# Causal attention with the diagonal blocks trimmed, another order on TensorE, and the reciprocal on ScalarE

### What does this kernel compute?

```python
def _L0_attn_ref(x, Wq, bq, Wk, bk, Wv, bv, Wo, bo):
    Q, K, V = (proj(Wq, bq), proj(Wk, bk), proj(Wv, bv))
    scores = jnp.einsum('bhnd,bhmd->bhnm', Q, K) / jnp.sqrt(jnp.float32(dk))
    scores = scores + power_law_mask(N, DECAY_SCALE)[None, None]   # -inf for m > n
    attn = jax.nn.softmax(scores, axis=-1)
    out = jnp.einsum('bhnm,bhmd->bhnd', attn, V)
    ...
    return out @ Wo + bo
x = x + _L0_attn_ref(_layernorm(x), ...)
x = x + _L0_ffn_ref(_layernorm(x), ...)     # one 1024 x 1024 product, its weight built from G1, G2
```

### Which lines change?

Three things. The last four blocks of a chunk are cut to the columns on and below the diagonal: `no` is 0, 128, 256 and 384 of 512 in them, and 0 elsewhere. On TensorE, pv and pr of step k-2 come ahead of the scores of step k, whose own waits are dropped from the third step on. The reciprocal on VectorE becomes a logarithm and two half exponentials of its negative on ScalarE, and the product behind it is done in two halves.

```diff
 def emit_ST(k):
-    w = [(aE, ng)] + stp_wait[j]
+    no = max(0, 128 * mt - 512 * c)
+    w = ([(aE, ng)] + stp_wait[j]) if k < 2 else []
-        stP[j][:, 0:512],
+        stP[j][:, no:512],
...
-        QTs[0:64, pi * SEQ + c * 512:pi * SEQ + (c + 1) * 512],
+        QTs[0:64, pi * SEQ + c * 512 + no:pi * SEQ + (c + 1) * 512],
...
 def emit_exp(k):
-    s.activation(PTb[:, slot * 1024:slot * 1024 + 512],
-                 stP[j][:, 0:512], AF.Exp,
+    s.activation(PTb[:, slot * 1024 + no:slot * 1024 + 512],
+                 stP[j][:, no:512], AF.Exp,
...
 def emit_mult(k):
-        PTb[:, slot * 1024:slot * 1024 + 512],
-        decayS[:, off:off + 512]),
+        PTb[:, slot * 1024 + no:slot * 1024 + 512],
+        decayS[:, off + no:off + 512]),
...
 def emit_attnV(k, pgate=None):
-    t.matmul(pv[cpi][0:64, :],
+    t.matmul(pv[cpi][0:64, no:512],
-             PTb[:, slot * 1024:slot * 1024 + 512],
+             PTb[:, slot * 1024 + no:slot * 1024 + 512],
...
-    rc = P.emit("vector", lambda v, cpi=cpi: v.reciprocal(
-        recipS[:, :], pr[cpi][:, :]),
-        waits=rcw, inc=vE)
+    rc1 = P.emit("scalar", lambda s, cpi=cpi: s.activation(
+        recipS[:, :], pr[cpi][:, :], AF.Ln),
+        waits=rcw, inc=aE)
+    rca = P.emit("scalar", lambda s: s.activation(
+        recipS[:, 0:256], recipS[:, 0:256], AF.Exp, scale=-1.0),
+        waits=[(aE, rc1)], inc=aE)
+    rcb = P.emit("scalar", lambda s: s.activation(
+        recipS[:, 256:512], recipS[:, 256:512], AF.Exp, scale=-1.0),
+        inc=aE)
+    P.emit("vector", lambda v, cpi=cpi, p=p, c=c: v.tensor_mul(
+        attn_outT[:, p * SEQ + c * 512:p * SEQ + c * 512 + 256],
+        pv[cpi][:, 0:256], recipS[:, 0:256]),
+        waits=[(aE, rca)])
     ae_ = P.emit("vector", lambda v, cpi=cpi, p=p, c=c: v.tensor_mul(
-        attn_outT[:, p * SEQ + c * 512:p * SEQ + (c + 1) * 512],
-        pv[cpi][:, :], recipS[:, :]),
-        waits=[(vE, rc)], inc=vE)
+        attn_outT[:, p * SEQ + c * 512 + 256:p * SEQ + (c + 1) * 512],
+        pv[cpi][:, 256:512], recipS[:, 256:512]),
+        waits=[(aE, rcb)], inc=vE)
...
 for k in range(S):
+    if k >= 2:
+        emit_attnV(k - 2)
     emit_ST(k)
     emit_exp(k)
     emit_mult(k)
-    if k >= 2:
-        emit_attnV(k - 2)
```

More of the change, by code:

```diff
@@ L566, in emit_ST @@
                     j = k % 2
-                    w = [(aE, ng)] + stp_wait[j]
-                    P.emit("tensor", lambda t, j=j, pi=pi, mt=mt, c=c: t.matmul(
-                        stP[j][:, 0:512],
+                    no = max(0, 128 * mt - 512 * c)
+                    w = ([(aE, ng)] + stp_wait[j]) if k < 2 else []
+                    P.emit("tensor", lambda t, j=j, pi=pi, mt=mt, c=c, no=no: t.matmul(
+                        stP[j][:, no:512],
                         KTs[0:64, pi * SEQ + mt * 128:pi * SEQ + (mt + 1) * 128],
-                        QTs[0:64, pi * SEQ + c * 512:pi * SEQ + (c + 1) * 512],
+                        QTs[0:64, pi * SEQ + c * 512 + no:pi * SEQ + (c + 1) * 512],
                         start=True, stop=True, tile_position=(0, 0)),
                         waits=w)
-                    P.emit("tensor", lambda t, j=j, pi=pi, mt=mt, c=c: t.matmul(
-                        stP[j][:, 512:1024],
+                    P.emit("tensor", lambda t, j=j, pi=pi, mt=mt, c=c, no=no: t.matmul(
+                        stP[j][:, 512 + no:1024],
                         KTs[64:128, pi * SEQ + mt * 128:pi * SEQ + (mt + 1) * 128],
-                        QTs[64:128, pi * SEQ + c * 512:pi * SEQ + (c + 1) * 512],
+                        QTs[64:128, pi * SEQ + c * 512 + no:pi * SEQ + (c + 1) * 512],
                         start=True, stop=True, tile_position=(64, 0)),
@@ L584, in emit_exp @@
                 def emit_exp(k):
+                    c, mt = steps[k]
                     j = k % 2
+                    no = max(0, 128 * mt - 512 * c)
                     slot = (g0 + k) % 4
@@ L589, in emit_exp @@
                         we.append((tE, gav[g0 + k - 4]))
-                    eh = P.emit("scalar", lambda s, j=j, slot=slot, pi=pi:
-                                s.activation(PTb[:, slot * 1024:slot * 1024 + 512],
-                                             stP[j][:, 0:512], AF.Exp,
+                    eh = P.emit("scalar", lambda s, j=j, slot=slot, pi=pi, no=no:
+                                s.activation(PTb[:, slot * 1024 + no:slot * 1024 + 512],
+                                             stP[j][:, no:512], AF.Exp,
                                              bias=negCS[:, pi:pi + 1]),
                                 waits=we, inc=aE)
-                    e_ = P.emit("scalar", lambda s, j=j, slot=slot, pi=pi:
-                                s.activation(PTb[:, slot * 1024 + 512:(slot + 1) * 1024],
-                                             stP[j][:, 512:1024], AF.Exp,
+                    e_ = P.emit("scalar", lambda s, j=j, slot=slot, pi=pi, no=no:
+                                s.activation(PTb[:, slot * 1024 + 512 + no:(slot + 1) * 1024],
+                                             stP[j][:, 512 + no:1024], AF.Exp,
                                              bias=negCS[:, pi:pi + 1]),
@@ L607, in emit_mult @@
                     slot = (g0 + k) % 4
+                    no = max(0, 128 * mt - 512 * c)
                     off = 384 + c * 512 - mt * 128
-                    P.emit("vector", lambda v, slot=slot, off=off: v.tensor_mul(
-                        PTb[:, slot * 1024:slot * 1024 + 512],
-                        PTb[:, slot * 1024:slot * 1024 + 512],
-                        decayS[:, off:off + 512]),
+                    P.emit("vector", lambda v, slot=slot, off=off, no=no: v.tensor_mul(
+                        PTb[:, slot * 1024 + no:slot * 1024 + 512],
+                        PTb[:, slot * 1024 + no:slot * 1024 + 512],
+                        decayS[:, off + no:off + 512]),
                         waits=[(aE, erh[k]), (aE, ae_decay)])
[L614 to L617, removed]
+                    m_ = P.emit("vector", lambda v, slot=slot, off=off, no=no: v.tensor_mul(
+                        PTb[:, slot * 1024 + 512 + no:(slot + 1) * 1024],
+                        PTb[:, slot * 1024 + 512 + no:(slot + 1) * 1024],
+                        decayS[:, off + no:off + 512]),
                         waits=[(aE, er[k])], inc=vE)
@@ L635, in emit_attnV @@
                     P.emit("tensor", lambda t, cpi=cpi, mt=mt, h0=h0, slot=slot,
-                           islast=islast:
-                           t.matmul(pv[cpi][0:64, :],
+                           islast=islast, no=no:
+                           t.matmul(pv[cpi][0:64, no:512],
                                     V[:, mt * 1024 + h0 * 64:mt * 1024 + h0 * 64 + 64],
-                                    PTb[:, slot * 1024:slot * 1024 + 512],
+                                    PTb[:, slot * 1024 + no:slot * 1024 + 512],
                                     start=(mt == 0), stop=islast,
@@ L643, in emit_attnV @@
                     P.emit("tensor", lambda t, cpi=cpi, mt=mt, h1=h1, slot=slot,
-                           islast=islast:
-                           t.matmul(pv[cpi][64:128, :],
+                           islast=islast, no=no:
+                           t.matmul(pv[cpi][64:128, no:512],
                                     V[:, mt * 1024 + h1 * 64:mt * 1024 + h1 * 64 + 64],
-                                    PTb[:, slot * 1024 + 512:(slot + 1) * 1024],
+                                    PTb[:, slot * 1024 + 512 + no:(slot + 1) * 1024],
                                     start=(mt == 0), stop=islast,
@@ L650, in emit_attnV @@
                     P.emit("tensor", lambda t, cpi=cpi, mt=mt, slot=slot,
-                           islast=islast:
-                           t.matmul(pr[cpi][0:64, :], ones64[:, :],
-                                    PTb[:, slot * 1024:slot * 1024 + 512],
+                           islast=islast, no=no:
+                           t.matmul(pr[cpi][0:64, no:512], ones64[:, :],
+                                    PTb[:, slot * 1024 + no:slot * 1024 + 512],
                                     start=(mt == 0), stop=islast,
@@ L656, in emit_attnV @@
                     P.emit("tensor", lambda t, cpi=cpi, mt=mt, slot=slot,
-                           islast=islast:
-                           t.matmul(pr[cpi][64:128, :], ones64[:, :],
-                                    PTb[:, slot * 1024 + 512:(slot + 1) * 1024],
+                           islast=islast, no=no:
+                           t.matmul(pr[cpi][64:128, no:512], ones64[:, :],
+                                    PTb[:, slot * 1024 + 512 + no:(slot + 1) * 1024],
                                     start=(mt == 0), stop=islast,
```

### What did one profiled run look like?

One profiled execution on the slowest core, in us unless ns is written; L12 is line 12 of the kernel. 1 busy time (PEld: TensorE's weight loads), 2 busy tenths in 40 slices (PEclk: granted clock), 3 DMA queues, 4 the chain that ended last, 5 costly groups with the idle time before them and its releaser, 6 DMA issues.

```text
span 1331.2 us, 14331 instructions; the slowest of 8 cores (1316.1 to 1331.2 us)
## 1 busy us (share of the span) xinstructions
PE 808.8 (61%) x3672; PEld 260.1 (20%) x3672; DVE 714.7 (54%) x1163; ACT 450.7 (34%) x795; POOL 166.3 (12%) x128
## 2 busy tenths in 40 slices
PE   0101476878478577576785685786728565746566
PEld 0000222312112112122121121121102221212122
DVE  4545332476674775774765865756735424343442
ACT  0001100176475573682764654756700000000000
POOL 2222200010301202301003340000002101010100
PEclk9999977979789688787886786897867768767777
DMA  4111603110300202103003200000041011011101
GB/s 102 48 63 63 80 1 48 32 49 1 80 1 8 73 1 33 48 1 64 17 1 79 81 32 1 1 1 1 1 95 64 0 64 64 21 43 64 64 32 64
DMA packets 39395, 52.55 MB, mean 39 GB/s; under 512 B 21782, under 2 KB 23830, under 8 KB 39192
## 3 DMA queue, kind: packets, MB, share of 16 engines
q1 hardware_dynamic: 18520, 43.25, 9.9%
q0 software_dynamic: 20800, 8.39, 5.7%
HBM read 51.63 MB, written 8.39 MB: 45 GB/s over the span
## 4 chain that ended last, share of the span: by engine, by line
PE 41%; DVE 22%; ACT 12%; issue 11%; DMA 9%; DVEq 3%; POOL 2%; SPq 0%; ACTq 0%; POOLq 0%
ACT PTb L591 9%; PE stP L370 9%; PE psF L874 7%; DMA xrot<-x 6%; DVE recipS L682 5%; PE stP L458 5%; PE pv L637 4%; PE stP L568 4%; PE psW L807 3%; PE pr L652 3%; DVE stat L217 3%; DVE PTb L614 2%; POOL sqscr L215 2%; DVE cmS L404 2%; DVE stat L231 2%
## 5 line engine op out<-in xcount | busy, mean ns | idle before, releaser
L591 ACT ACTIVATE PTb<-stP,negCS 128x512 bf16<-128x512 f32 x320 | 227.6, 711 | 198.7 <-PE stP L574 197.7
L637 PE MATMUL pv<-PTb,V 128*64 128x512 bf16 x320 | 147.9, 462 | 135.8 <-DVE PTb L614 123.2
L596 ACT ACTIVATE PTb<-stP,negCS 128x512 bf16<-128x512 f32 x320 | 227.9, 712 | 0.0
L609 DVE TENSOR_TENSOR PTb<-PTb,decayS 128x512 bf16<-128x512 bf16 x320 | 151.0, 472 | 116.9 <-ACT PTb L591 116.7
L614 DVE TENSOR_TENSOR PTb<-PTb,decayS 128x512 bf16<-128x512 bf16 x320 | 152.6, 477 | 17.7 <-ACT PTb L596 1.3
L568 PE MATMUL stP<-QTs,KTs 64*128 64x512 bf16 x320 | 145.3, 459 | 16.9 <-ACT PTb L596 9.2
L645 PE MATMUL pv<-PTb,V 128*64 128x512 bf16 x320 | 152.8, 478 | 0.0
L239 ACT ACTIVATE stat<-stat 128x1 f32<-128x1 f32 x32 | 6.5, 203 | 431.9 <-DVEq L234 431.9
L574 PE MATMUL stP<-QTs,KTs 64*128 64x512 bf16 x320 | 147.2, 465 | 0.0
L658 PE MATMUL pr<-PTb,ones 128*64 128x512 bf16 x320 | 146.3, 457 | 0.0
L652 PE MATMUL pr<-PTb,ones 128*64 128x512 bf16 x320 | 146.1, 457 | 0.0
(11 more groups left out here) (87 smaller groups left out, 999.8 us busy)
## 6 DMA issues: line engine op xcount, KB each, us to landing
xrot<-x SPq DMA_DIRECT2D x32, 512.0 KB, 4.2
g1b<-g1rep SPq DMA_DIRECT2D x32, 256.0 KB, 2.6
g2b<-g2rep SPq DMA_DIRECT2D x32, 256.0 KB, 3.0
out<-outbuf SPq DMA_DIRECT2D x8, 1024.0 KB, 5.0
Wqp<-wq POOLq DMA_DIRECT2D x8, 256.0 KB, 4.8
Wkp<-wk POOLq DMA_DIRECT2D x8, 256.0 KB, 6.0
WvS<-wv POOLq DMA_DIRECT2D x2, 1024.0 KB, 13.8
WoS<-wo POOLq DMA_DIRECT2D x1, 2048.0 KB, 18.7
```

What stands on the lines that cost most here:

```text
L591: s.activation(PTb[:, slot * 1024:slot * 1024 + 512], stP[j][:, 0:512], AF.Exp, bias=negCS[:, pi:pi + 1]),
L596: s.activation(PTb[:, slot * 1024 + 512:(slot + 1) * 1024], stP[j][:, 512:1024], AF.Exp, bias=negCS[:, pi:pi + 1]),
L609: P.emit("vector", lambda v, slot=slot, off=off: v.tensor_mul(PTb[:, slot * 1024:slot * 1024 + 512], PTb[:, slot * 1024:slot * 1024 + 512] ...
L637: t.matmul(pv[cpi][0:64, :], V[:, mt * 1024 + h0 * 64:mt * 1024 + h0 * 64 + 64], PTb[:, slot * 1024:slot * 1024 + 512], start=(mt == 0), s ...
```

### How fast was the old version?

| | |
|---|---|
| time, median of 2 runs | 1334.64 us (1328.44 to 1340.84) |
| profiled execution: its time; its span | 1332.77 us; 1331.2 us |
| busy: TensorE, VectorE, ScalarE | 808.8, 714.7, 450.7 us |
| the exponent bound (L428) ready, first and last of four pairs in a row | 441.4 and 717.1 us |
| Q and K of a next pair, first matmul to the first score matmul | 599.8 to 627.2 us |
| exponential of 128x512 (L591, L596), 640 of them | 711 and 712 ns each |
| VectorE reciprocal of 128x512 (L682), 32 of them; the product behind it (L685) | 3350 ns each; 692 ns each |
| granted clock, share of full: 627.2 to 634.3, 634.3 to 640.0, 641.6 to 645.2, 680.0 to 690.0 us | 0.50, 0.99, 0.57, 1.00 |

### What did the forecast say?

The loop of two steps, no longer ScalarE, was to bound attention: 42.3 + 12.6 + 4.5 + 4 = 63.4 us a pair, 1.1 less than before, about 9 over 8 pairs; so 1325 us, between 1280 and 1390 with 8 chances in 10.

### Did it help?

Change in run time: +5.4%.

The changed kernel takes 1404.53 us (median of 11 runs, 1395.75 to 1414.78), the kernel before 1332.95 us beside it. The ratio is 1.0542, with a 95% interval of 1.0505 to 1.0579: slower by 5.4%. The profiled execution took 1414.78 us, with a span of 1413.2 us on core 7.

What follows compares the result with a forecast made beforehand.

Steps and rivals of the forecast that it cites:

- the length of the ring: Attention's loop of two steps across ScalarE, VectorE and TensorE: 3.02 us at full clock, 1.51 a step, 1.86 at the lower clock.
- all 28 full steps of a pair: Untrimmed steps of a pair's attention, costed at the full-clock loop: 42.3 us.
- slow steps and filling: Low-clock steps and pipeline filling in a pair's attention: 4 us after the change, 7.8 before.
- the way to the other side: TensorE idles more, clock low for half the steps: 28 at 1.69 us, some 1365 us; slower by over 2%: 0.32.
- The 12 trimmed steps: Diagonal blocks of a pair, whose loop shrinks with their columns: an estimated 1.05 us each, 12.6 in all.
- The ends of three chunks: ScalarE's logarithm and two half exponentials at chunk ends: 1.5 us counted three times, 4.5 a pair.
- three stalls of 3.70 us: ScalarE's idle time behind each reciprocal inside a pair, 11.1 us in all, which the change removes.

### Why the forecast of 1325 us was wrong

The cause of the slowdown is the new order on TensorE. With the order put back alone the changed kernel took 1237.96 us instead of 1404.53; with the order alone added, the kernel before took 1497.86 us instead of 1334.38. It costs about 165 us either way. The other two parts of the change gain: with the diagonal blocks cut alone the kernel took 1304.26 us, 30.1 less, and the reciprocal moved to ScalarE gave another 66.3. Together they are 96.4 us, and the order took more than that.

Some words for what follows. A pair of heads has 40 steps of attention, each one block of 128 keys for a chunk of 512 queries: the scores (two matmuls on TensorE), two exponentials on ScalarE, two multiplications on VectorE, and pv and pr (four matmuls on TensorE). 28 of the steps are full, and 12 are trimmed by the change. The forecast took one pair of the kernel before, 64.5 us of attention, and made 63.4 of it.

**How the order costs, first part: the length of the ring.** TensorE works through its list in order. In the old list the scores of step k stood ahead of pv and pr of step k-2, and ScalarE had its next scores while VectorE multiplied. In the new list the scores of step k stand behind pv of step k-2, which waits for that step's multiplication, which waits for its exponentials. So two steps can't take less than exponentials, multiplication, pv and pr, scores in a row. The prediction read the pieces from the trace, estimated two of them, and summed them to 1.51 us a step at full clock and 1.86 at the lower one. Measured were 1.52 and 1.85, against 1.14 and 1.53 in the kernel before. This step was right. At full clock alone it costs, as an estimate, 0.38 us on each of 28 full steps in 8 pairs, 85 us.

**Second part: the clock, and here the prediction failed.** It costed all 28 full steps of a pair at full clock (28 x 1.51 = 42.3 us) and put slow steps and filling together at 4 us, as if the clock would rise as soon as the long stalls were gone. The low clock for half of the steps was named only as the way to the other side, at 1365 us. In the changed kernel TensorE was at 0.50 (1.2 GHz) for most of the attention. The table is worked out from the traces of all 8 cores, 64 attentions for each kernel, each from a pair's first exponential to its last:

| kernel | granted clock in attention, mean (lowest to highest) | us of one attention, mean |
|---|---|---|
| before | 0.82 (0.75 to 0.87) | 62.7 |
| changed | 0.58 (0.50 to 0.68) | 70.5 |
| changed, order put back | 0.84 (0.67 to 0.94) | 50.8 |
| changed, with the matmuls that add zeros | 0.84 (0.75 to 0.92) | 65.7 |

A mean of 0.58 of two levels, 0.50 and 1.00, is full clock for about a sixth of the time. That is less than even the way to the other side allowed for. In 14 of the 64 attentions the clock never rose. In the one of them on core 7 that was read, TensorE waited 0.54 us in every 3.70 of full steps, 1.3 to 1.5 us behind the end of each chunk but the last, and once, in the first chunk, 2.91 us. Before, the clock was low behind each stall of 3.70 us and came back about 3 us after TensorE had work again, in which it did not wait (core 2: busy for all of the 3.60 us from 641.60 to 645.20; a matmul of 512 columns takes 0.60 us at 641.59 and 0.40 at 644.66).

That filling the waits raises the clock is shown by a run, not only argued: with 560 matmuls that add zeros put into TensorE's idle time, the changed kernel took 1354.84 us instead of 1404.53, its clock over the spans was 0.824 to 0.839 instead of 0.701 to 0.748, and its step at full clock was still 1.52 us. So at least 49.7 of the 166.6 us that the order costs belong to the clock; it is a lower bound, as the added matmuls made slow steps longer, 1.96 us instead of 1.85. What is left between that run and the one with the old order, 1354.84 - 1237.96 = 116.9 us, at nearly the same clock, is the longer ring and what the added matmuls cost.

The Trainium skill says in "TensorE: Matmul & The Clock Gate", section "What's actually happening", that a gate sets TensorE's clock to 1.2 or 2.4 GHz by how busy the array has been of late. The windows agree: whole ones show 0.50 or 1.00, and extra work alone raised the share at 1.00. The same page's section "A second HAM failure mode: psum-queue depth-cycling" tells of a kernel in which short idle times between groups of matmuls make the clock go up and down. Here it rose inside 49 of the 64 attentions of the changed kernel, and in 14 it was low from end to end.

**The sum, with the measured terms.** In a pair that ran at 0.50 throughout (core 7), attention took 735.8 - 662.8 = 73.0 us, where the forecast had 63.4. 28 full steps at 1.85 are 51.8 (forecast 42.3). The 12 trimmed steps, at 4.18 for three, are 16.7 (forecast 12.6). The ends of three chunks at 0.63 beyond a slow step are 1.9 (forecast 4.5). The rest is 2.6 (forecast 4), of which 2.0 are in the first chunk, whose three trimmed steps took 6.19. Two terms are too small. The full steps are so by the clock alone. The trimmed steps are so by the clock only in part: at full clock three of them took 3.78 us on core 4, where the forecast's 1.05 a step makes 3.15. So their price was 0.21 us a step too low even there, 2.5 us a pair and, as an estimate, 20 us over 8 pairs; it was a guess by the columns, read from no row.

As an estimate, 9.6 us for each of 8 pairs is 77 us, and the measured time lies 80 above the forecast. That the two agree so well is in part luck: the pair is near the mean of its core, whose eight attentions took 66.6 to 79.8 us (this one 70.7 from first to last exponential, mean 70.8), but of the 82.0 us between the profiled spans of 1413.2 and 1331.2 us only 65.6 lie inside the attentions; 9.4 lie between them, and 7.0 ahead of the first and behind the last.

**The reciprocal.** The prediction had three stalls of 3.70 us in a pair replaced by 1.5 us of ScalarE each. With the old order the replacement pushed the exponentials back by 1.34 us at full clock, so this term was right. 11.1 - 4.0 = 7.1 us a pair would be 57 of the 66.3 us measured. The rest fits the clock over the spans, 0.821 to 0.838 with the reciprocal on ScalarE against 0.795 to 0.811 with the trimming alone, but no run shows it by itself.

**The trimming.** Its gain was never costed by itself in the prediction, only inside the ring. Alone it gave 3.8 us a pair. ScalarE's own spacing would have given 4.8; what holds the shortest steps back was not tried.

**What stays open.** The same ring stayed at 0.50 for a pair's whole attention on core 7 and rose to full in the middle of one on core 4 (clock 0.67 over the 99.2 us from 548.2 to 647.4, Q and K of the next pair included), and nothing that was read says why one rises and the other doesn't. The run with added matmuls shortened TensorE's waits and raised its work at once; which of the two the clock follows was not told apart.

### What carries over to other kernels?

In a pipeline over several engines that each work in order, find for every queue how many steps lie between producing and consuming, and sum the ring that the order closes: moving one stage ahead of another in TensorE's list took one step of slack away, and 1.14 us a step became 1.52. Where such a ring, and not TensorE's own work, sets the pace, don't cost TensorE at full clock because its waits are short: here a step took 1.85 us at the lower clock, and the attention ran at it for about five sixths of its time. A change of three parts should be measured in parts: two of these were worth 7% together and the third hid them.

### What was not expected of the hardware?

Matmuls that compute nothing made a kernel faster: 560 of them, 128 x 64 by 512 columns, took 49.7 us off. And a ring of short waits could go with a low clock for longer than a long stall did: behind stalls of 3.70 us the clock came back after about 3 us of unbroken work, while in the ring, with 0.54 us of waiting in 3.70 and up to 1.5 us at the ends of chunks, it was 0.50 for a whole attention of about 70 us in 14 of 64.
